# Attention stage of a graph network: scatters by slot 9, two products on VectorE, residual added on VectorE

**Profile.** How to read it: one execution, slowest core, us unless ns; L and a number is a source line. 1 busy time by engine, 2 the same in 40 slices (tenths; PEclk the granted TensorE clock), 3 DMA queues, 4 the chain that set the end, 5 groups by cost and what they waited for, 6 DMA issues and landing times. The chain is left out here.

```text
span 1183.8 us, 22101 instructions
## 1 busy us (share of the span) xinstructions
PE 984.7 (83%) x5858; PEld 601.9 (51%) x5858; DVE 847.9 (72%) x1915; ACT 576.8 (49%) x1101; POOL 713.3 (60%) x526
## 2 busy tenths in 40 slices
PE   4664899999999899998999989872699999999900
PEld 2332233444444444444444344331699999999900
DVE  7995866776866776687677667334589898999734
ACT  5333266665665665566566556630233333333324
POOL 4775065576776676677667667666155555555534
PEclk9997599999999998999999899975699999999955
DMA  4557312332232132223213221002577777777468
GB/s 130 167 158 213 94 49 69 90 82 76 60 104 72 52 91 77 67 76 100 74 46 98 76 66 49 17 19 83 174 216 222 218 217 219 215 224 218 147 183 251
DMA packets 111558, 143.73 MB, mean 121 GB/s; under 512 B 18208, under 2 KB 83616, under 8 KB 111520
## 3 DMA queue, kind: packets, MB, share of 16 engines
q1 hardware_dynamic: 102816, 125.31, 37.6%
q0 software_dynamic: 8704, 17.97, 4.3%
HBM read 107.02 MB, written 35.93 MB: 121 GB/s over the span
## 5 line engine op out<-in xcount | busy, mean ns | idle before, releaser
L684 POOL TENSOR_TENSOR weights<-weights,adj_T 128x1024 f32<-128x1024 f32 x128 | 299.8, 2362 | 204.7 <-ACT weights L767 204.7
L767 ACT ACTIVATE weights<-psum 128x512 f32<-128x512 f32 x512 | 291.5, 596 | 193.0 <-PE psum L1016 180.2
L937 DVE TENSOR_REDUCE minus_max<-psum 128x2 f32<-128x1024 f32 x256 | 305.9, 1214 | 74.2 <-PE psum L1029 74.0
L1185 POOL DMA_INDIRECT outs_by_choice<-block_out,row_of_result x144 | 157.8, 1096 | 143.1 <-DVE row_of_result L1235 53.5
L1016 PE MATMUL psum<-q_stack,k_stack 98*128 98x512 bf16 x512 | 187.4, 401 | 37.0 <-ACT weights L767 35.8
L1014 PE MATMUL psum<-log_adj_T,four_ident 128*128 128x512 f32 x512 | 194.9, 493 | 0.9 <-ACT weights L767 0.6
L1029 PE MATMUL psum<-k_stack,q_stack 96*128 96x512 bf16 x512 | 165.4, 407 | 23.1 <-ACT four_ident L756 13.6
L1290 PE MATMUL psum<-block_T_parts,w_parts 128*128 128x256 f32 x1296 | 177.6, 292 | 2.5 <-DVE block_T_parts L1212 2.5
L1290 PEld LDWEIGHTS psum<-block_T_parts,w_parts 128*128 128x128 f32 x1296 | 162.4, 194 | 11.6 <-DVE block_T_parts L1212 6.2
L693 POOL DMA_INDIRECT rows_by_expert<-xn,row_index x128 | 127.4, 995 | 35.0 <-issue 32.1
L981 PE MATMUL psum<-weights,v_pad 128*32 128x512 f32 x1024 | 137.4, 609 | 0.4 <-POOL weights L684 0.4
(11 more groups left out here) (140 smaller groups left out, 1184.5 us busy)
## 6 DMA issues: line engine op xcount, KB each, us to landing
w_block<-w SPq DMA_DIRECT2D x72, 384.0 KB, 3.4
adj_T<-adjT SPq DMA_DIRECT2D x16, 1024.0 KB, 5.7
w_block<-w SPq DMA_DIRECT2D x72, 192.0 KB, 2.6
qk_parts_dram<-qk_parts SPq DMA_DIRECT2D x16, 768.0 KB, 4.1
q_stack<-qk_parts_dram SPq DMA_DIRECT2D x192, 64.0 KB, 2.2
k_stack<-qk_parts_dram SPq DMA_DIRECT2D x192, 64.0 KB, 2.2
block_rows<-rows_by_expert SPq DMA_DIRECT2D x72, 130.0 KB
results_of_choices<-outs_by_choice SPq DMA_DIRECT2D x32, 256.0 KB, 4.2
```

The lines of the kernel that those rows point to most:

```text
L684: pool.tensor_tensor(ex[:, s % RING, :, :], ex[:, s % RING, :, :], adj[:, u, s % HALF // 2, :].unsqueeze(1).to_broadcast([P, 2, NODES]), A ...
L767: act.activation(ex[:, s % RING, h, :], ST[h], ACT.Exp, scale=DH ** -0.5).then_inc(exp_ready, 1)
L937: dve.tensor_reduce(mx[:, 2 * (1 - u) + g, col:col + 2], SM[s % 2], AX.X, ALU.max, negate=True).then_inc(max_done, 1)
L1185: pool.indirect_dma_start(outs_d[:, :], bass.IndirectOffsetOnAxis(ap=dest[:, q, t:t + 1], axis=0), yr[:, q, t, :], None).then_inc(y_out[q] ...
```

**Old kernel.**

| | value |
|---|---|
| median of three runs | 1183.84 us |
| profiled execution: own time / span | 1186.04 us / 1183.8 us |
| busy share: TensorE, VectorE, GpSimd, ScalarE | 83%, 72%, 60%, 49% |
| granted TensorE clock, whole span / 300 to 600 us | 0.908 / 0.95 |
| busy in 300 to 600 us: TensorE, VectorE, GpSimd, ScalarE | 278.8, 212.3, 207.6, 181.8 us |
| row scatters issued in 300 to 600 us (eight per graph) | 58, so 41.4 us per graph |

**Computes.**

```python
x = x + gnn(layernorm(x), adj)
    # scores = q @ k.T / 4 + log(adj + 1e-6)     per head, 512 x 512
    # attn = softmax(scores); out = (attn @ v) @ Wo.T + bo
x = x + ffn(layernorm(x))
    # top 2 of 8 experts by router probability; silu(x w1) * (x w3) @ w2
```

**Change tried.** Slots 5 and 13 stop being masked: VectorE multiplies their exponentials by adj + 1e-6. The adjacency tile of these slots is needed both as a logarithm (slots 4 and 12) and plain, so the logarithm goes to a buffer of its own, and GpSimd adds the 1e-6 to three tiles instead of two, at slot 12 instead of 8. The eight row scatters move from slots 0, 1, 4, 5, 8, 9, 12, 13 to 0, 1, 4, 4, 5, 5, 8, 9. The residual is no longer added by an identity matmul and copied out by ScalarE at slot 9; VectorE adds it while it reads the output from PSUM. The last two of four weight buffers of the experts are allocated after the attention stage.

```diff
 POOL_SLOTS = (2, 3, 6, 7, 10, 11, 14, 15)
-MASK_SLOTS = tuple(s for s in range(SLOTS) if s not in POOL_SLOTS)
+DVE_SLOTS = (5, 13)
+MASK_SLOTS = tuple(s for s in range(SLOTS) if s not in POOL_SLOTS + DVE_SLOTS)
+SCATTER_SLOTS = (0, 1, 4, 4, 5, 5, 8, 9)
...
-        STATS_AT = ((9, 0), (10, 0), (10, 1))
+        STATS_AT = ((9, 1), (10, 0), (10, 1))
...
+                            wait_alone(sp, m, made_dve, N_DVE * b)
                             wait_pos(sp, made_pool, N_POOL * b)
                             load_adj(b + 1, v)
...
-                        if rows and s in MASK_SLOTS:
-                            scatter(b - 3, 1 - u, MASK_SLOTS.index(s))
-                        if maxima and s == 8:
-                            wait_alone(pool, m, adj_loaded[v], 16 * nv + 16)
-                            pool.tensor_scalar(adj[:, v, 1::2, :], adj[:, v, 1::2, :], ADJ_EPS, 1.0,
+                        for i, at in enumerate(SCATTER_SLOTS):
+                            if rows and s == at:
+                                scatter(b - 3, 1 - u, i)
+                        if maxima and s == 12:
+                            wait_alone(pool, m, log_whole, b + 2)
+                            pool.tensor_scalar(adj[:, v, 1:, :], adj[:, v, 1:, :], ADJ_EPS, 1.0,
                                                ALU.add, ALU.mult).then_inc(adj_ready, 1)
...
                     if k == 1:
-                        wait_alone(act, m, log_high, b + 1)
-                        act.activation(adj[:, u, 0::2, :], adj[:, u, 0::2, :], ACT.Ln, bias=eps[:, 0:1]
+                        wait_alone(act, m, mask_ready, b)
+                        act.activation(whole[:, :, :], adj[:, u, 0::2, :], ACT.Ln, bias=eps[:, 0:1]
                                        ).then_inc(log_whole, 1)
...
-                        if s == 9 and tail:
-                            act.wait_ge(wo_psum, b)
-                            act.copy(m.x[:, bass.ds((b - 1) * TILES, TILES), :],
-                                     MISC.rearrange("p (t c) -> p t c", t=TILES)).then_inc(x1_ready, 1)
...
+                def residual(c):
+                    wait_alone(dve, m, wo_psum, c + 1)
+                    xc = m.x[:, bass.ds(c * TILES, TILES), :]
+                    dve.tensor_tensor(xc, MISC.rearrange("p (t c) -> p t c", t=TILES), xc, ALU.add
+                                      ).then_inc(x1_ready, 1)
...
+                            if half == 1 and scores and s in DVE_SLOTS:
+                                if s == DVE_SLOTS[0]:
+                                    dve.wait_ge(adj_ready, b + 1)
+                                dve.wait_ge(exp_ready, EXPS * b + 2 * s + 2)
+                                dve.tensor_tensor(ex[:, s % RING, :, :], ex[:, s % RING, :, :],
+                                                  adj[:, u, s % HALF // 2, :].unsqueeze(1).to_broadcast(
+                                                      [P, 2, NODES]), ALU.mult).then_inc(made_dve, 1)
...
+                            if tail and (s, half) == (9, 0):
+                                residual(b - 1)
...
-                        if s in MASK_SLOTS:
+                        if s + 1 in MASK_SLOTS:
                             pe.wait_ge(exp_ready, EXPS * vb + 2 * (s + 1) + 2)
+                        elif s in MASK_SLOTS:
+                            pe.wait_ge(exp_ready, EXPS * vb + 2 * s + 2)
+                            pe.wait_ge(made_dve, N_DVE * vb + DVE_SLOTS.index(s + 1) + 1)
...
-                            pe.matmul(MISC, m.ident[:, :],
-                                      m.x[:, bass.ds((b - 1) * TILES, TILES), :].rearrange(
-                                          "p t c -> p (t c)"), start=True, stop=False)
                             for t in range(TILES):
                                 last = pe.matmul(MISC[:, t * P:(t + 1) * P], anT[:, t * P:(t + 1) * P],
-                                                 m.wo[:, :], start=False, stop=(t == TILES - 1))
+                                                 m.wo[:, :], start=True, stop=True)
```

More of the change, by code:

```diff
@@ L64 @@
 EXPS = 2 * SLOTS
-N_POOL = len(POOL_SLOTS)
+N_POOL, N_DVE = len(POOL_SLOTS), len(DVE_SLOTS)
 SHIFTS = 2
@@ L140, in place @@
     m.psum = ctx.enter_context(nc.psum_tensor("psum", [P, 8, 512], F32))
-    m.w13 = sb("w13_block", [P, DEEP, 2, FT, P])
+    m.w13 = [sb(f"w13_block{q}", [P, 2, FT, P]) for q in range(EARLY)]
     m.number = sb("expert_of_block_f", [P, N_BLOCKS])
@@ L415, in w13_in @@
 def w13_in(sp, m, w13_d, e, q):
-    sp.dma_start(m.w13[:, q, :, :, :].rearrange("p a t h -> p (a t h)"),
+    sp.dma_start(m.w13[q][:, :, :, :].rearrange("p a t h -> p (a t h)"),
                  w13_d[bass.ds(e, 1), :, :].squeeze(0)).then_inc(m.w13_loaded[q], 16)
@@ L544, in stage_attention @@
         eps = sb("adj_eps", [P, 1])
+        whole = sb("log_adj_whole", [P, 2, NODES])
         osb = sb("values_T", [P, NODES])
@@ L584, in stage_attention @@
         adj_ready = sem("adj_eps_added")
-        log_high, log_whole, mask_ready = sem("log_adj_high"), sem("log_adj_whole"), sem("log_adj_split")
+        log_whole, mask_ready = sem("log_adj_computed"), sem("log_adj_split")
         st_ready, exp_ready = sem("scores_ready"), sem("exp_ready")
         sm_ready, max_done = sem("scores_for_max"), sem("max_done")
-        made_pool = sem("products_of_pool")
+        made_dve, made_pool = sem("products_of_dve"), sem("products_of_pool")
         pv_done, osb_ready = sem("values_summed"), sem("values_copied")
@@ L745, in log_mask @@
                         wait_alone(act, m, adj_loaded[u], 16 * n + 16)
-                        act.activation(mask[:, u, 0, :, :], adj[:, u, 0::2, :], ACT.Ln, bias=eps[:, 0:1]
-                                       ).then_inc(log_high, 1)
+                        act.activation(mask[:, u, 0, :, :], adj[:, u, 0::2, :], ACT.Ln, bias=eps[:, 0:1])
                     if k == 1:
-                        wait_alone(act, m, log_high, b + 1)
-                        act.activation(adj[:, u, 0::2, :], adj[:, u, 0::2, :], ACT.Ln, bias=eps[:, 0:1]
+                        wait_alone(act, m, mask_ready, b)
+                        act.activation(whole[:, :, :], adj[:, u, 0::2, :], ACT.Ln, bias=eps[:, 0:1]
                                        ).then_inc(log_whole, 1)
@@ L808, in split_log @@
                     dve.wait_ge(log_whole, b + 1)
-                    dve.tensor_tensor(mask[:, u, 1, :, :], adj[:, u, 0::2, :],
+                    dve.tensor_tensor(mask[:, u, 1, :, :], whole[:, :, :],
                                       mask[:, u, 0, :, :].bitcast(F32), ALU.subtract
@@ L1127, in stage_experts @@
         w13_parts = sb("w13_parts", [P, 2, 2, 2 * FT * P], F32R)
+        m.w13 += [sb(f"w13_block{q}", [P, 2, FT, P]) for q in range(EARLY, DEEP)]
         w13 = m.w13
@@ L1201, in split_weights @@
                     high, low = w13_parts[:, q % 2, 0, :], w13_parts[:, q % 2, 1, :]
-                    whole = w13[:, q, :, :, :].rearrange("p a t h -> p (a t h)")
+                    whole = w13[q][:, :, :, :].rearrange("p a t h -> p (a t h)")
                     dve.tensor_copy(high, whole).then_inc(w_high, 1)
```

**Effect.** Change in run time: -6.4%.

The changed kernel takes 1107.73 us (median of four runs, 1103.97 to 1113.1), the kernel before 1184.6 us beside it: ratio 0.9356, 95% interval 0.9313 to 0.9398, so 76.9 us less.

The account below looks back on a forecast made before the run. TensorE's queue sets the pace, with one hole per graph; 2.2 + 2 + 0.9 + 0.9 - 1.2 was summed to about 4.8 us per graph, 67 us in some 14 graphs, 72 us with the ends: 1112 us, range 1085 to 1146.

Parts of the forecast that it names:

- The main cause: ScalarE's norm waits up to 2.6 us for slot 13's row scatter; TensorE stands up to 2.7 us, then clocks lower.
- Scatters ended early: Scatters ending by slot 9 remove ScalarE's norm wait, 2 to 2.5 us per graph, and 2 us of lower TensorE clock.
- Residual added by VectorE instead of TensorE and ScalarE: On TensorE, dropping the identity matmul spares about 0.9 us per graph.
- Two slots multiplied by VectorE instead of masked by TensorE: TensorE spares about 0.9 us for each slot without mask matmuls; VectorE gets two products of about 1.2 us.
- cost of 1.2 us: VectorE is backlogged around slots 5 to 8, so slot 5's product probably costs 1.2 us; slot 13 looks free.
- forecast of 4.8 us per graph: Sum per graph, 2.2 + 2 + 0.9 + 0.9 - 1.2, for some 14 graphs: 67 us, 72 us with the ends.
- 0.9 us of slot 5: TensorE's saving from slot 5's dropped mask matmuls, said to be eaten by the 1.2 us cost of its VectorE product.
- slip in ahead: Four scatters in slots 4 and 5 hold GpSimd back, so VectorE's product may start before GpSimd's; no size given.
- strongest way to slower: Both VectorE products land behind GpSimd's, 2.4 to 3.4 us late; TensorE's clock falls twice per graph, about 1205 us; slower 0.06.

**Why the prediction was right, and where a step failed.**

The time forecast was 1112 us and 1107.73 us were measured. **The main cause** is the one the prediction put first: the row scatter of slot 13 kept ScalarE's norm waiting, the exponentials came late, and TensorE stood 2.6 us per graph and then ran at the lower clock. In one graph of the kernel before, the stand reads so (timeline, 446.5 to 462 us):

```profile
451.18 1.09 PE L1016 MATMUL psum<-q_stack,k_stack 98*128 98x512 bf16 x2 [2.72 <-ACT weights L767]
```

Behind it the granted clock stands at 0.50 (the stretch from 451 to 457 us, in the columns length, busy us and count of TensorE, its weight loads, VectorE, ScalarE, GpSimd, then granted clock, DMA share, GB/s):

```profile
451.00:457.00 6.00, 5.82 (x16) 2.88 (x16) 1.23 (x1) 2.67 (x6) 5.16 (x3) 0.50 0.33 82
```

With the scatters alone ended by slot 9, at slots 0, 1, 4, 5, 8, 8, 9, 9, the kernel before fell from 1183.87 to 1137.13 us, which is 46.7 of the 76.9 us; the granted clock from 300 to 600 us rose from 0.95 to 1.00, and TensorE's wait for ScalarE fell from 18.0 us in seven graphs to 6.0 us in eight. With one scatter put back to slot 13 the changed kernel took 1175.74 us.

Point by point, with the time per graph taken in the middle of the attention stage:

- **Scatters ended early, forecast 2.2 us of wait and 2 us of clock per graph.** Right in mechanism, a little too large. The graphs of that run come every 38.2 us instead of 41.7, so 3.5 us. Half of it is TensorE's wait, shorter by 1.8 us (18.0 / 7 less 6.0 / 8). The other half is the clock: TensorE's busy time for the same matmuls falls from 38.7 to 36.9 us per graph. The Trainium skill ("TensorE: Matmul & The Clock Gate", Part 1) says that the throttled state is the default and that activity releases it; the rows agree, 0.95 with the hole and 1.00 without.
- **Residual added by VectorE instead of TensorE and ScalarE, forecast 0.9 us per graph.** Right in size: with the scatters early, adding it on VectorE (together with the separate buffer for the logarithm) takes the graphs from 38.2 to 37.4 us, and undoing it alone in the changed kernel from 35.8 to 36.9 us, so 0.8 and 1.1 us. The whole times differ by 16.0 us (1137.13 to 1121.17 us) and 17.7 us (1107.73 to 1125.45 us).
- **Two slots multiplied by VectorE instead of masked by TensorE, forecast 0.9 us saved twice less 1.2 us, so 0.6 us per graph.** Too small: from the kernel with early scatters and the residual to the changed one the graphs go from 37.4 to 35.8 us, so 1.6 us, and the whole time by 13.4 us (1121.17 to 1107.73 us). The cost of 1.2 us was set too high: TensorE's weight loads, which overlap its matmuls, wait 1.45 us per graph for VectorE's maxima instead of 0.65 us, but TensorE's own busy time falls by 1.5 us per graph. The scatters move together with the products in this step.
- **The sum.** The three steps give 46.7 + 16.0 + 13.4 = 76.1 us of the 76.9. The forecast of 4.8 us per graph does not add up its own terms: 2.2 + 2 of the scatters, 0.9 for each of two slots, 0.9 of the identity matmul, less 1.2, make 5.7 us, so about 80 us in 14 graphs and not 67. The 0.9 us of slot 5 was left out although the cost of 1.2 us already stood against it. That 72 us lay so near to 76.9 is therefore in part luck: one term too large, one too small and one left out.

**The step that failed** is that the terms were added as if each stood alone. With the scatters placed as in the change (two each in slots 4 and 5) and nothing else changed, the kernel took 1198.95 us, 15 us more than before. There a VectorE addition of 32 elements per partition took 5.3 us, because it ended only after both of GpSimd's products; TensorE stood 3.9 us and fell to the lower clock. With everything but the two products in place the kernel took 1180.08 us, with the same 5.3 us and the same stand. The prediction saw that an operation with two SBUF inputs waits for GpSimd's product, and said that four scatters in slots 4 and 5 may let VectorE's product slip in ahead. It put no price on this, and it decides most of the gain: with two of the four moved on to slots 8 and 9, the changed kernel took 1164.92 us, so 57 of the 77 us were gone. In most graphs of that run the product of slot 5 took 3.43 instead of 1.22 us; a graph in which it came first took 36.8 us, the others 40.6 to 42.0. So the strongest way to slower, products of VectorE behind GpSimd's, exists; it hits slot 5 alone here and ends at 1165 us, not at 1205.

The Trainium skill ("SBUF — State Buffer", section "Who interferes with whom") says that a VectorE instruction with two SBUF inputs contends with a GpSimd instruction that reads SBUF, over ports that are an exclusive lock. Its section "Summary: rules for kernel authors" says that the second one to issue blocks until the first finishes. The traces agree where one product is waited out: with the two scatters moved on, the addition that began during GpSimd's first product took 1.16 us, until that product ended. The 5.3 us differ from the rule: there the addition began 0.6 us before the first product and still ended only after the second.

What stays open is why the addition takes 0.18 us in one case and 5.3 us in another. Where a GpSimd product followed directly on a scatter, an addition that began 0.15 to 0.25 us after the scatter's start took 0.18 us, 40 times out of 40 and in the two slow kernels too; one that began 0.37 or 0.38 us after it took 5.3 us, 20 times out of 20. The scatter alone does not hold the addition up: where no product followed directly, additions that began 0.4 to 0.9 us after a scatter's start took 0.18 us.

**What to carry to other kernels.**

Look for a wait that makes TensorE stand: beside its own length it costs the time at the lower clock behind it, here as much again. When work on GpSimd is moved, check which two-input operations of VectorE it now meets, down to the tiny ones, and time the parts of a change together as well as apart: early scatters were worth 47 us at one set of slots and cost 15 us at another, and the same two products gained 72 us beside one set and cost 44 us beside the other. Add up a forecast twice, as a term that is left out can hide behind one that is too large.

**What the runs showed of the hardware that was not expected.**

A VectorE addition that takes 0.18 us when free took 1.8 us when it began during the first of two GpSimd products, and 5.3 us when it began 0.37 or 0.38 us into the scatter ahead of them: it slipped in between the two products in the first case and not in the second. VectorE's product of slot 5, begun while a scatter was still on GpSimd (441.12 us, scatter until 441.82 us), ran at its full speed of 1.22 us, and GpSimd's two products behind the scatter took 5.07 us instead of 4.68. TensorE's stand of 0.96 us per graph left the granted clock at 1.00, and so did stands of 1.1 us; stands of 2.7 us (before) and 3.9 us were followed by matmuls at the lower level. The four runs of the changed kernel differ by 9 us, the shortest (1103.97 us) at a mean granted clock of 0.927 and the longest (1113.1 us) at 0.916.
